# Expert weights loaded inside the last attention batch, block loops written out, and token placement worked out in two parts

### What is the reference?

```python
xn = layernorm(x)
# attention with clipped relative positions, K = 64
scores = einsum('bhid,bhjd->bhij', qh, kh)
bias_r = einsum('bhid,rd->bhir', qh, rel_pe)              # 129 values a row
bias   = take_along_axis(bias_r, clip(j - i, -K, K) + K)
s = (softmax(scores + bias) @ vh) @ out_w.T + out_b
# mixture of experts on xn
logits = sigmoid(xn @ gate_w + gate_b)
values, indices = top_k(logits, 2); values /= sum(values)
f = xn + mlp(xn, shared) + sum_k values[k] * expert[indices[k]](xn)
# mlp(x, wg, wu, wd) = (silu(x @ wg) * (x @ wu)) @ wd
out = x + s * silu(f)
```

### Which lines change?

It does four things. The weights get a layout by expert and are loaded by the window that a piece lies in, one window's pieces in each of the last batch's quads 1 to 3 and in the quad after it; `xs`, `cy2` and `cs` move behind the windows. The last batch's row scatters are done in its first two quads, the table of places is loaded in its third, and the first four gathers are issued in its fourth. `place()` is split into `ranks_in_order()` and `places()`, the second one after the steps (-1, 2) and (-1, 3) in place of before them, with half of the clears. `rounds` and `pairs` are written out in full, in place of a loop between the first and the last round.

```diff
@@ -202,16 +202,21 @@
         at = 0
-        wgu, at = carve(win_flat, at, (KT, NE + 1, 2 * FFN_I))
+        wgu, at = carve(win_flat, at, (NE + 1, KT, 2 * FFN_I))
+        wgu_end = at
+        wgu = wgu.rearrange("p e k i -> p k e i")
         wdn, at = carve(win_flat, at, (NE + 1, D))
-        xs, at = carve(win_flat, at, (XS, D))
         xsT, at = carve(win_flat, at, (2, KT, P))
         egate, at = carve(win_flat, at, (2, FFN_I))
         hid, at = carve(win_flat, at, (2, FFN_I))
         hidT, at = carve(win_flat, at, (2, P))
         ysb, at = carve(win_flat, at, (XS, D))
+        cout, at = carve(win_flat, at, (XS, D))
+        WINDOW = HI * EPITCH
+        assert at <= NQ * WINDOW
+        xs, at = carve(win_flat, NQ * WINDOW, (XS, D))
         cy2, at = carve(win_flat, at, (XS, D))
-        cout, at = carve(win_flat, at, (XS, D))
         cs, at = carve(win_flat, at, (LS, D))
         assert at <= ARENA
         cy1 = xs
@@ -318,15 +323,9 @@
         def rounds(eng, total, emit, size=XS):
             assert total % size == 0 and total >= size
-            for u in range(size):
-                emit(u, u, 0)
-            if total > 2 * size:
-                with eng.Fori(1, total // size - 1) as i:
-                    for u in range(size):
-                        emit(size * i + u, u, i)
-            if total > size:
+            for i in range(total // size):
                 for u in range(size):
-                    emit(total - size + u, u, total // size - 1)
+                    emit(size * i + u, u, i)
...
@@ -482,6 +475,8 @@
                 if s.rb:
                     q = (s.qd + 2) % NQ
+                    if s.G == 0:
+                        sp.wait_ge(S("routed"), 1)
                     for half in range(2):
                         sp.wait_ge(S(f"bias_out{half}"), 16 * (s.G + 3))
                         n0, whole = half * HALF, HALF - 2
@@ -506,51 +501,56 @@
                         wait(sp, S(f"win{s.p1q}_{half}"), 48 * (s.p1b + 1) if s.p1 else 0)
                         sp.dma_start(bias_d[s.p0q % 2, hs].rearrange("h p c -> p h c")[:, :, 0:NREL],
                                      bias_sb[:, half]).then_inc(S(f"bias_out{half}"), 16)
+                if s.last and s.qd >= 1 or s.after and s.qd == 0:
+                    load_weights(s)
+            def load_weights(s):
+                q = s.G - 1 - NQ * (NB - 1)
+                sp.wait_ge(S("st_done"), 16 * s.G)
+                sp.wait_ge(S("max_done"), HI * s.G)
+                w = S("mlp_in")
+                def mine(end):
+                    return q * WINDOW < end <= (q + 1) * WINDOW
+                for e in range(NE + 1):
+                    if mine((e + 1) * KT * 2 * FFN_I):
+                        for side, src in ((0, swg if e == NE else ewg[e]), (1, swu if e == NE else ewu[e])):
+                            sp.dma_start(wgu[:, :, e, side * FFN_I:(side + 1) * FFN_I],
+                                         src.rearrange("(k p) i -> p k i", p=P)).then_inc(w, 16)
+                for e in range(NE + 1):
+                    if mine(wgu_end + (e + 1) * D):
+                        sp.dma_start(wdn[:, e], swd if e == NE else ewd[e]).then_inc(w, 16)
             def rows_stored():
                 for u in range(2):
                     sp.wait_ge(S(f"xn_out{u}"), 16 * NB // 2)
                     sp.wait_ge(S(f"xT_out{u}"), 16 * NB // 2)
-            def tables_used():
-                sp.wait_ge(S("routed"), 1)
-            bodies(sp, emit, {1: rows_stored, 3: tables_used})
-            sp.wait_ge(S("st_done"), 16 * NQ * NB)
-            sp.wait_ge(S("max_done"), HI * NQ * NB)
-            w = S("mlp_in")
-            for e in range(NE):
-                for side, src in ((0, ewg), (1, ewu)):
-                    sp.dma_start(wgu[:, :, e, side * FFN_I:(side + 1) * FFN_I],
-                                 src[e].rearrange("(k p) i -> p k i", p=P)).then_inc(w, 16)
-                sp.dma_start(wdn[:, e], ewd[e]).then_inc(w, 16)
-            for side, src in ((0, swg), (1, swu)):
-                sp.dma_start(wgu[:, :, NE, side * FFN_I:(side + 1) * FFN_I],
-                             src.rearrange("(k p) i -> p k i", p=P)).then_inc(w, 16)
-            sp.dma_start(wdn[:, NE], swd).then_inc(w, 16)
-            for k in range(2):
-                sp.wait_ge(S(f"s_out{k}"), 16 * NT // 2)
+            bodies(sp, emit, {1: rows_stored})
             sp.wait_ge(S("exp_done"), 16 * NQ * NB)
             sp.wait_ge(S("pv_done"), TB * NQ * NB)
             def load_tile(n, u):
                 sp.dma_start(cs[:, u], s_d[rows_of(n)]).then_inc(S(f"tile_in{u}"), 16)
-            for n in range(LS):
-                load_tile(n, n)
             def store_y(n, slot, i):
                 u = slot % XS
-                if slot == 0 and not isinstance(n, int):
+                if n == LS:
+                    for k in range(2):
+                        sp.wait_ge(S(f"s_out{k}"), 16 * NT // 2)
+                    for m in range(LS):
+                        load_tile(m, m)
+                if slot == 0 and 1 <= i <= NB:
                     sp.dma_start(kept[:, bass.ds(i - 1, 1)].rearrange("p b j d -> p (b j) d"), x_rows[i - 1]).then_inc(S("x_kept"), 16)
                 sp.wait_ge(S("y_ev"), n + 1)
                 alone(sp)
                 sp.dma_start(eout_d[rows_of(n)], ysb[:, u]).then_inc(S(f"y_out{u}"), 16)
-            assert NBLK // (2 * XS) - 2 == NB
+            assert NBLK // (2 * XS) - 2 == NB and LS == 2 * XS
             rounds(sp, NBLK, store_y, 2 * XS)
             def store_tile(n, slot, i):
...
@@ -647,47 +647,60 @@
                         if c == 2 and s.p1:
                             store_maxima(s)
                         split_low(s, c)
-                spread_rows(s)
+                if not s.last:
+                    spread_rows(s)
                 if s.oproj:
                     store_attention(s, (2, 3))
                 if s.p1 and not s.proj:
                     store_maxima(s)
                 if s.oproj:
                     store_attention(s, (4, 5))
-            def spread_rows(s):
-                if (isinstance(s.b, int) and s.b < 0) or s.after:
-                    return
-                if isinstance(s.b, int) and s.b == 0 and s.qd < 2:
-                    return
-                tiles = range(s.G - 2 + min(s.qd, 2), s.G - 1 + min(s.qd + 1, 2)) if s.last else [s.G - 2]
-                for t in tiles:
-                    u, n = (t % 2, t // 2) if isinstance(t, int) else (s.qd % 2, 2 * s.b + s.qd // 2 - 1)
-                    scatter(t, u, n)
-            def scatter_ready():
-                pool.wait_ge(S("routed"), 1)
-                pool.wait_ge(S("order_zeroed"), 16)
-            assert NT == NQ * NB
-            bodies(pool, emit, {3: scatter_ready})
-            for k in range(4):
-                pool.wait_ge(S(f"scatter{k // 2}_{k % 2}"), 16 * NT // 2)
-            pool.dma_start(order[:], order_d.rearrange("(p b) c -> p (b c)", p=P)).then_inc(S("order_in"), 16)
-            pool.wait_ge(S("order_in"), 16)
-            for u in range(2):
-                pool.wait_ge(S(f"xn_out{u}"), 16 * NB // 2)
-            pool.wait_ge(S("st_done"), 16 * NQ * NB)
-            pool.wait_ge(S("max_done"), HI * NQ * NB)
-            for n in range(NBLK):
+                if s.last:
+                    spread_rows(s)
+                if s.last and s.qd == 2:
+                    load_order()
+                if s.last and s.qd == 3:
+                    pool.wait_ge(S("order_in"), 16)
+                    for n in range(XS):
+                        gather_rows(n)
+            def load_order():
+                for k in range(4):
+                    pool.wait_ge(S(f"scatter{k // 2}_{k % 2}"), 16 * NT // 2)
+                pool.dma_start(order[:], order_d.rearrange("(p b) c -> p (b c)", p=P)).then_inc(S("order_in"), 16)
+            def gather_rows(n):
                 u = n % XS
                 if n >= XS:
                     pool.wait_ge(S(f"xs_in{u}"), 16 * (n // XS))
                     pool.wait_ge(S("xs_turned"), n - XS + 1)
                 g.indirect_dma_start(xs[:, u], None, xn_d,
                                      bass.IndirectOffsetOnAxis(ap=order[:, n:n + 1], axis=0)).then_inc(S(f"xs_in{u}"), 16)
+            def scatter_ready():
+                pool.wait_ge(S("routed"), 1)
+                pool.wait_ge(S("order_zeroed"), 16)
+                for u in range(2):
+                    pool.wait_ge(S(f"xn_out{u}"), 16 * NB // 2)
+            def spread_rows(s):
+                if s.b < 0 or s.after or s.last and s.qd >= 2:
+                    return
+                if s.b == 0 and s.qd < 2:
+                    return
+                if s.b == 0 and s.qd == 2:
+                    scatter_ready()
+                tiles = range(s.G - 2 + 2 * s.qd, s.G + 1 + 2 * s.qd) if s.last else [s.G - 2]
+                for t in tiles:
```

(38 more changed lines are left out.)

### What does the profiler show before the change?

The page is one execution under the profiler, slowest core; times in us unless marked ns, Lnnn a source line. Parts: engine busy times, 40 slices in busy tenths (PEclk is TensorE's granted clock), DMA queues, the critical chain, the costliest instruction groups (busy, mean ns, idle before and its releaser), DMA issues.

```text
span 2193.7 us, 46361 instructions
## 1 busy us (share of the span) xinstructions
PE 1850.4 (84%) x13796; PEld 1176.0 (54%) x13797; DVE 1598.2 (73%) x5890; ACT 909.2 (41%) x1958; POOL 719.7 (33%) x1043
## 2 busy tenths in 40 slices
PE   4517899999999999998999989899998588888765
PEld 2303555555555555555555555555555466666554
DVE  6887888788887888887788888788874233333777
ACT  2202444444444444444444444444445233333333
POOL 2201222223222233222223322222332444443776
PEclk8657999999999999999999999899999799999999
DMA  9948899888988988897898988789881655556887
GB/s 312 333 111 214 223 245 234 235 234 232 243 232 226 247 235 248 226 241 208 221 246 241 244 227 232 207 231 251 232 218 39 211 153 166 165 152 158 240 253 217
DMA packets 504263, 481.72 MB, mean 220 GB/s; under 512 B 42146, under 2 KB 473586, under 8 KB 504066
## 3 DMA queue, kind: packets, MB, share of 16 engines
q1 hardware_dynamic: 447938, 408.02, 67.7%
q0 software_dynamic: 28448, 44.76, 7.9%
q10 hardware_dynamic: 27680, 26.52, 3.9%
HBM read 278.64 MB, written 199.89 MB: 218 GB/s over the span
## 4 chain that ended last, share of the span: by engine, by line
PE 48%; DVE 20%; DMA 12%; issue 12%; POOL 6%; SPq 1%; ACT 1%; DVEq 0%; POOLq 0%; ACTq 0%
PE bank L775 9%; PE bank L747 7%; PE bank L801 7%; DMA kept<-mrow 7%; PE bank L951 6%; DVE dump L1379 5%; PE bank L751 4%; PE bank L962 3%; DMA arena<-expert_out,idx 3%; DVE mrest L1378 3%; PE bank L824 2%; DVE columns L1400 2%; DVE bias_sb L1391 2%; PE bank L943 2%; PE bank L750 2%
## 5 line engine op out<-in xcount | busy, mean ns | idle before, releaser
L1114 ACT ACTIVATE kept<-bank 128x512 f32<-128x512 f32 x1024 | 607.1, 597 | 809.2 <-PE bank L751 797.4
L1378 DVE TENSOR_REDUCE mrest<-bank 128x1 f32<-128x256 f32 x1024 | 431.0, 421 | 193.2 <-PE bank L775 130.7
L1379 DVE CUSTOM_DVE_ANT_0 dump<-bank,arena 128x256 bf16<-128x256 f32 x1024 | 424.8, 415 | 0.0
L775 PE MATMUL bank<-kept 96*128 96x128 bf16 (+4 forms) x3072 | 372.7, 264 | 12.5 <-DVE mwin L1379 11.8
L747 PE MATMUL bank<-ident,arena 128*128 128x128 f32 x1536 | 354.0, 285 | 0.9 <-ACT kept L1114 0.9
L1391 DVE SCALAR_TENSOR_TENSOR bias_sb<-tri,bank 128x129 f32<-128x129 f32 x1024 | 286.1, 348 | 60.1 <-PE bank L790 58.9
L603 POOL TENSOR_TENSOR parts<-columns,parts 128x512 bf16<-128x512 f32 x96 | 111.5, 1162 | 628.5 <-DVE parts L1402 628.2
L747 PEld LDWEIGHTS bank<-ident,arena 128*128 128x128 f32 x1536 | 193.5, 142 | 205.4 <-issue 110.5
L775 PEld LDWEIGHTS bank<-kept 96*128 96x128 bf16 (+1 forms) x3072 | 196.8, 102 | 180.0 <-issue 116.4
L750 PE MATMUL bank<-kept 98*128 98x64 bf16 (+3 forms) x1024 | 282.2, 276 | 0.0
L751 PE MATMUL bank<-kept 98*128 98x448 bf16 (+3 forms) x1024 | 281.8, 275 | 0.0
(11 more groups left out here) (148 smaller groups left out, 2662.5 us busy)
## 6 DMA issues: line engine op xcount, KB each, us to landing
arena<-bias_rows SPq DMA_DIRECT2D x128, 768.0 KB, 9.1
kept<-qk_parts SPq DMA_DIRECT2D x192, 384.0 KB, 7.7
bias_rows<-bias_sb SPq DMA_DIRECT2D x128, 516.0 KB
qk_parts<-parts SPq DMA_DIRECT2D x96, 384.0 KB
qk_parts<-parts SPq DMA_DIRECT2D x96, 256.0 KB
expert_out<-arena SPq DMA_DIRECT2D x144, 128.0 KB
arena<-bias_rows SPq DMA_DIRECT2D x256, 64.0 KB, 8.8
qk_parts<-parts SPq DMA_DIRECT2D x96, 128.0 KB
```

Source lines behind the costliest of these rows:

```text
L775: mm = pe.matmul(bank[to, c0:c0 + m], q[:, h, rows], k[:, X, h, j0:j0 + m], start=True, stop=True)
L1114: a.activation(probs[:, J % 2, h], ST[un % 2][:, :], ACT.Exp).then_inc(S("exp_done"), 1)
L1378: v.tensor_reduce(mrest[:, un:un + 1], FB[un % 3][:, EPITCH:L], AX.X, ALU.max)
L1379: v.tensor_tensor_reduce(dump[:, un % 2, 0:EPITCH], FB[un % 3][:, 0:EPITCH], win[:, s.p1q, window_at(un), 0:EPITCH], 1.0, -3.4028234663852 ...
```

### How fast was the old version?

| what | before |
|---|---|
| time, median of 3 runs | 2189.39 us (2186.61 to 2191.99) |
| the profiled execution's own time | 2195.46 us |
| its span in the profile | 2193.7 us |
| TensorE (PE) matmul busy | 1850.4 us, 84% |
| VectorE (DVE) busy | 1598.2 us, 73% |
| ScalarE (ACT) busy | 909.2 us, 41% |
| GpSimd (POOL) busy | 719.7 us, 33% |
| chain that ended last | PE 48%, DVE 20%, DMA 12%, issue 12%, POOL 6% |
| DMA | 481.72 MB, mean 220 GB/s |

### What did the forecast say?

Bounds: DVE in routing, weight loads then GpSimd at the hand-over, looped expert rounds, GpSimd's gathers in combining. 7 + 17 + 27 + 2 = 53 us off 2189.4 gives 2136; likeliest 2137, 2118 to 2160 us in 8 of 10 cases.

### Did it help?

The edit saved 2.7% of the run time.

The changed kernel takes 2129.59 us (median of 4 runs, 2124.14 to 2136.98) against 2188.18 us before (4 runs, 2186.61 to 2191.99): ratio 0.9732, 95% interval 0.9697 to 0.9767, so 51 to 66 us less. The profiled execution took 2124.14 us, its span is 2122.3 us. That is the fastest of the four, and the profiled execution of the kernel before, 2195.46 us, was slower than its four timed ones: the two profiles lie 71.4 us apart, the medians 58.6.

A forecast was written before the change was run, and what follows sets the result against it.

The forecast's parts named there:

- Routing: Before the attention, where DVE bounds: places and half the clears move behind the next bias rows; of 16.6 us, 7 us stay.
- Hand-over: Attention to experts: TensorE no longer waits for the last of 51 weight loads, GpSimd's fifth gather limits next; 17 us.
- Loops: Expert stage: 16 looped rounds of eight blocks, 16.2 us each, fall to about 14.5 us written out; 27 us.
- Combining stage: Last stage, held by GpSimd's gathers, which were already written out: 2 us.
- The strongest way to slower: Written-out expert blocks: instruction fetch costs each of 144 blocks 0.6 us, 86 us in all, about 2222 us; slower had 0.03.

### Why was the prediction right, and where its sum was off?

The forecast was 2137 us, 53 us less, within 2118 to 2160 us; measured were 2129.6 us, 58.6 us less (51 to 66). **The main cause of the outcome** is two gains of about equal size: TensorE's written-out code in the expert stage, and the hand-over from attention to experts without long waits for weights and rows. With the loops alone written out the kernel fell from 2193.8 to 2164.1 us and the expert stage by 27.0 us. The hand-over, from the last row maxima to the first turn of gathered rows, fell from 50.4 to 28.6 us; with everything but the written-out loops the kernel took 0.9888 of its time before, some 25 us less.

- **Routing, forecast 7 us.** The second half of the placement was to move behind the next bias rows, and DVE to be free again at about 184.6. It was at 185.06, and the first maxima of the attention began 7.2 us earlier. With the placement in two parts alone the trace shows the same 7.2 us, and the whole time a ratio of 0.9986 (0.9967 to 1.0004), which holds both 7 us and nothing.
- **Hand-over, forecast 17 us, measured 21.8.** The mechanism was right: with the weights, the order table and four gathers moved under the attention, GpSimd's last attention stores and the fifth gather behind them are the next limit. With only the table and the gathers put back behind the attention, 10.6 of the 21.8 us returned, and the kernel took 2149.3 us. The term was too small, as it took the stores' old distance from the projection's start. The third of the last four stores went out 9.6 us after it before (1708.36 less 1698.76) and 5.3 us after it now (1677.51 less 1672.19). Two things make up these 4.3 us. The first is the landing of the stores before it: DVE's third addition, which waits for one of them, began 6.2 us after the projection's start before and 4.3 us now, since a store landed in 2.0 us in place of 3.9 us. The other 2.4 us lie between that addition and the store on GpSimd's queue: 3.4 us from start to start before and 1.0 us now, and for most of this pause GpSimd waited for nothing that the profile shows. The kernel before:

```profile
1698.76 3.72 PE L859 MATMUL bank<-wo_sb,o2T 128*128 128x256 f32 x16 [0.86 <-ACT o2T L1125]
...
1704.95 0.42 DVE L1483 TENSOR_TENSOR s_sb<-bank,bo_bc 128x256 f32<-128x256 f32 x1 [3.73 <-DMA attn_out<-s_sb]
...
1708.36 1.09 POOL L642 DMA_DIRECT2D attn_out<-s_sb  x2 [5.95 <-issue]
...
1725.18 2.07 PE L951 MATMUL bank<-arena 128*128 x4
```

  The kernel after:

```profile
1672.19 3.72 PE L872 MATMUL bank<-wo_sb,o2T 128*128 128x256 f32 x16 [0.86 <-ACT o2T L1137]
...
1676.51 0.42 DVE L1506 TENSOR_TENSOR s_sb<-bank,bo_bc 128x256 f32<-128x256 f32 x1 [1.86 <-DMA attn_out<-s_sb]
1676.69 1.13 PE L964 MATMUL bank<-arena 128*128 x4 [0.33 <-ACT arena L1152]
...
1677.51 0.54 POOL L642 DMA_DIRECT2D attn_out<-s_sb  x1 [1.69 <-DVE s_sb L1506]
```

  Issues in the DMA view, 1670 to 1740 us of the kernel before and 1630 to 1682 us of the kernel after; the last number is us to landing:

```profile
attn_out<-s_sb POOLq DMA_DIRECT2D x4, 128.0 KB, 3.9
```

```profile
attn_out<-s_sb POOLq DMA_DIRECT2D x6, 128.0 KB, 2.0
```

  Before, the stores shared the DMA engines with the 51 weight loads: the engines' share was 0.97 from 1700 to 1723 us. The forecast moved the loads away and did not price what their absence does to the stores. The Trainium skill says in DMA: Bandwidth & Descriptors, Rules for kernel authors, that DMAs issued from SP, ACT and GpSimd all run on the same 16 engines and interleave; the two landing times agree with that. The pause is another matter. With the weights loaded early and only the table and the gathers put back behind the last stores, the stores landed in 2.0 us, and the pause was 3.4 us all the same. It is 3.4 us in the four kernels in which the table's load follows the last stores, and 1.0 us in the four in which it does not; its cause stays open.
- **The clock at the hand-over, for which the sum had no term.** TensorE stood idle for 21.46 us before the first turn of the kernel before, and its granted clock from 1723 to 1729 us, at the head of the expert stage, was 0.50 (1.2 of 2.4 GHz); in the kernel after, where it does not stand idle so long, it was 1.00 from 1672 to 1686 us. The first four turns took 1.11 us and take 0.60, the first four expert products took 2.07 us and take 1.13 (the products' rows are shown above), so these two steps alone are 1.45 us.
- **Loops, forecast 27 us, measured 26 less 4.9.** The step from one already written-out round to the price of the others was right: a round fell by 1.63 us (16.05 to 14.42), 26 us for 16 rounds. The stage fell only by 22.8 us, as the sum left out another part of the change: eight loads of attention tiles now stand on SyncE between the eighth and the ninth store of results, the ninth store is late, and DVE waits 4.80 us for its slot. With the loops put back and these loads left where they are, the second round was long too, 20.4 us against 16.1; with the loads spread one behind each store it took 14.9 us in place of 19.4. The whole kernel was not measurably faster for that (0.9733 against 0.9732 of the time before). The Trainium skill, Perfetto Trace Analysis, DMA Optimizations, counsels separate issuing engines for inputs and outputs above all where there are loops; that was not tried here, and the wait of the ninth store behind eight loads on one queue is a case in which it bears.
- **Where the loop's cost sat.** It was TensorE's own queue. With TensorE's loops alone put back, and every other engine's code written out, a round took 16.1 to 16.3 us again where the clock was full. TensorE waited there for nothing but itself: over the 16 rounds the medians of its idle time at the turn of a round and in the two steps behind it were 0.69, 0.76 and 0.53 us in the kernel before, and are 0.03, 0.43 and 0.25 us written out; with TensorE's loops alone put back they were 0.83, 0.81 and 0.26 us. From before to after that is 1.27 of the 1.63 us; the rest is spread over the other steps. Written out, a round has nine register operations fewer, and the loop's own instructions are gone; which of the two cost the time is not shown. The idle time that is left stands where a round reads ten expert numbers for its eight blocks, the two extra ones in its first two steps; leaving those out was not tried. The Trainium skill, Perfetto Trace Analysis, Sequencer Loop, has a sequencer read one instruction after the other and execute control instructions itself; that fewer register operations go with shorter issue times agrees with it.
- **Combining stage, forecast 2 us, measured 0.4.** GpSimd's gathers hold it: 128 of them, 0.997 us each before and 0.994 us after, with some 0.3 us between, which makes 166 of the stage's 179 us in both traces.
- **The strongest way to slower, 0.6 us lost to instruction fetch in each of 144 blocks, did not come.** Instruction queues moved 2.8 MB in place of 2.4 MB, and five of the eight steps of a round take 1.62 us (median), where the looped rounds took 1.62 to 1.86 us in the same steps.
- **What was luck.** The forecast sum of 53 us meets the 52.5 us of the stages only because its errors cancel: 4.8 us too little for the hand-over, 4.2 us too much for the loops and 1.6 us too much for the combining stage.
- **What stays open.** The stages with changed code sum to 52.5 us and the medians differ by 58.6 us; 52.5 lies within the interval. In the two profiles the steps from the second to the last quad differ by 19 us more. Of these, 17.3 us come ahead of the last four quads, in code that is the same, and no batch of four quads differs by more than 3.4 us. In eight profiles of eight kernels, the whole stretch took between 1446 and 1465 us, with the loops written out (1446, 1453, 1456, 1463) and without (1458, 1460, 1463, 1465). The order leans one way, but single runs of the kernel before alone lay between 2185 and 2205 us, so it is not shown that the change has a part in it.

### What carries over to other kernels?

Price a hardware loop on the bounding engine from one round that is already written out beside it, by position in the round: here the loss sat at the turn of a round and in the two steps behind it, in that engine's own queue. When loads move away from a hand-over, look at what else used the DMA engines there, and at what the transfers that moved along now stand in front of on their queue. A stage whose code did not change differed here by 1.3% between two profiles (1465 and 1446 us); cut the span into stages before giving that to the change.

### What did the runs show of the hardware beyond that?

A load of an expert number into a register took TensorE's queue 0.30 us, and a register operation up to 0.15 us; nine more of the latter in a round, with the loop's own instructions, went with 1.63 us on an engine whose products filled 87% of the stretch from 1760 to 2000 us before. With TensorE's loops alone put back the granted clock was 0.94 from 1740 to 1940 us in the one run there was; with all loops back it was 1.00 in the same stretch. That was not followed further. GpSimd's queue paused 3.4 us before the third of the last four stores in the four kernels in which the order table is loaded behind them, and 1.0 us in the other four.
